# One of the eight compares of each decoded weight chunk moved from VectorE to GpSimd

### What is the reference?

```python
x = x + _L0_attn_ref(_layernorm(x, axis=-1), ...)
x = x + _L0_xattn_ref(_layernorm(x, axis=-1), ...)   # two quantized linears
x = x + _L0_ffn_ref(_layernorm(x, axis=-1), ...)

def _ghost_linear(x, idx, lut):      # HIDDEN = 512, INTER = 1376, LUT_SIZE = 16
    w = lut[idx]
    return jnp.einsum('bsh,oh->bso', x, w)
gate = _ghost_linear(x, gate_idx, lut)
up = _ghost_linear(x, up_idx, lut)
h = jax.nn.silu(gate) * up
return _ghost_linear(h, down_idx, lut)
```

### What was edited?

The compare with the constant 14, the last of each chunk's eight, is issued by GpSimd as the same tensor_scalar on the same 128 x 1024 f16 tile. It waits for the chunk's index tile and for its ring slot, as VectorE does, and has a semaphore of its own, on which TensorE waits before a chunk's last "onehot" step and ScalarE before it overwrites an index tile. VectorE does the seven others. The string MERGE is another one: it has the same 1,210 letters in the same numbers, in another order (three of its eleven lines are shown on each side).

```diff
 MERGE = (
-    "AeeAAeeweeeeeAeeeeeeeAAAAAAAeeAeAeAAeeeeeAAAAeeeemeeeemeAemeeeeeeeeeAeeAmmmemmmAAemAeeemeAmeeemewmmemmAmAAmeme"
-    "eeeAmeeeeeeemeeemeeAmememmeeeAeeeeeeeeeeAeeememeeeemmeeeemeemmeemmemeeeeemmmwmmemmeeemweeeeeewweeeeeeeeeeeeeeB"
-    "eeeeeeeeBeBeeeeeeBewBBBBBBBweeweBeeeeewBweewBeeeweeeeeeweeBeeeeeeeeBeeBenwweeeBneeeeweeeeeeeenwwwneeweeeeeBeen"
...
+    "AAAeAAAAAAeAeAAAAeAeeeeeAAeAAmeeeAmeeeeewAAmmemmmmeAeAeeeeemeeemeemeeeeeeemAmeeeeeAAmmAAeeeememeeeemeeeeeemmee"
+    "eAeeeeemeeeeememAmmemeeeeeeeeeeemweeeAeAeeeemeeeememmeeeememmeeeemmmeeememmeeemmeeeemeweemeeeemeeewwweeeeeeeBw"
+    "eeweBeBeeeBewwBwBBBBBBwweeeeeBweBeeewBBwBeeeBeeeeeeeeeweenBeeeeeewweweeeweeeeenwwweeeeeweneeweenwneeeeeeBBnwww"
...
@@ -296,6 +296,7 @@
         diag_ready, compact_ready, onehot_ready, onehot_used, half_ready = (
             sem("diag_ready"), sem("compact_ready"), sem("onehot_ready"), sem("onehot_used"), sem("half_ready"))
         id16_ready = sem("id16_ready")
+        last_ready = sem("last_ready")
         weight_hi, weight_lo = sem("weight_hi"), sem("weight_lo")
         x_in = [sem(f"x_in_{m}") for m in range(TILES)]
         xnat_in, side_in, ctx_in = sem("xnat_in"), sem("side_in"), sem("ctx_in")
@@ -507,6 +508,13 @@
                     rsqrt_rows(1, 2 * b + 1)
                 elif kind == "stats3":
                     rsqrt_rows(1, 2 * b + 2)
+                elif kind == "onehot" and m == GROUPS - 1:
+                    g = GROUPS * b + m
+                    pool.wait_ge(compact_ready, b + 1)
+                    if g >= RING:
+                        pool.wait_ge(onehot_used, g - RING + 1)
+                    nc.gpsimd.tensor_scalar(onehots[:, g % RING, 1, :], onehot_src[:, b % 2, :], float(LUT - 2), None,
+                                            ALU.is_equal).then_inc(last_ready, 1)
                 elif kind == "length":
                     pool.wait_ge(n2_ready, n)
                     nc.gpsimd.tensor_tensor(rn[:], rn[:], mhalf[:], ALU.pow).then_inc(rn_ready, 1)
@@ -572,6 +580,7 @@
                     act.wait_ge(onehot_idx[b % 2], onehot_loads(b))
                     if b >= 2:
                         act.wait_ge(onehot_ready, GROUPS * (b - 1))
+                        act.wait_ge(last_ready, b - 1)
                     words, halves = onehot_words(b), onehot_src[:, b % 2, :].rearrange("p (a n) -> p a n", a=2)
                     if b < GU_CHUNKS:
                         words = words.rearrange("p (k a n) -> p a k n", k=KD, a=2)
@@ -734,7 +743,7 @@
                         dve.wait_ge(compact_ready, b + 1)
                     if g >= RING:
                         dve.wait_ge(onehot_used, g - RING + 1)
-                    for v in range(2):
+                    for v in range(1 if m == GROUPS - 1 else 2):
                         last = V.tensor_scalar(onehots[:, g % RING, v, :], onehot_src[:, b % 2, :], float(2 * (2 * m + v)), None, ALU.is_equal)
                     last.then_inc(onehot_ready, 1)
                 elif kind == "stats":
@@ -922,6 +931,8 @@
                         pe.wait_ge(diag_ready, 7)
                         pe.wait_ge(id16_ready, 1)
                     pe.wait_ge(onehot_ready, g + 1)
+                    if m == GROUPS - 1:
+                        pe.wait_ge(last_ready, b + 1)
                     if m == 0 and b:
                         pe.wait_ge(weight_hi, 2 * b - 1)
                         pe.wait_ge(weight_lo, 2 * b - 1)
```

More of the change, by code:

```diff
@@ L51 @@
 MERGE = (
-    "AeeAAeeweeeeeAeeeeeeeAAAAAAAeeAeAeAAeeeeeAAAAeeeemeeeemeAemeeeeeeeeeAeeAmmmemmmAAemAeeemeAmeeemewmmemmAmAAmeme"
-    "eeeAmeeeeeeemeeemeeAmememmeeeAeeeeeeeeeeAeeememeeeemmeeeemeemmeemmemeeeeemmmwmmemmeeemweeeeeewweeeeeeeeeeeeeeB"
-    "eeeeeeeeBeBeeeeeeBewBBBBBBBweeweBeeeeewBweewBeeeweeeeeeweeBeeeeeeeeBeeBenwweeeBneeeeweeeeeeeenwwwneeweeeeeBeen"
-    "BwewnwwnnwneBeBBneeeeBwwnwweewenwwwnwwnenwneeBwwBwBeeweeeeenewweeeeeeeeBnnneeeeewweBewwennwewnenBeeeneeeewewee"
-    "neeeeeweeeewewweeeenweeBwewnwneeeeeeweeeeeeeeeenwwnenxeeenwnenwewenwwewwewnwnnwxnxwnnwwwnwnwwwwfxxxffxffffCfxf"
@@ L57 @@
[L57 to L61, removed]
@@ L62 @@
-    "zzhzzhhhhhzhzhhhzzhzhhzzhzhzzhzhzhzhzhzzzzzhzzzhzzzzzzzzhhzhhhhzzzzhzzzzhhiiiiiiiiiiiiiiiiiiiiiiiiiiiiiiiiiiii"
+    "AAAeAAAAAAeAeAAAAeAeeeeeAAeAAmeeeAmeeeeewAAmmemmmmeAeAeeeeemeeemeemeeeeeeemAmeeeeeAAmmAAeeeememeeeemeeeeeemmee"
+    "eAeeeeemeeeeememAmmemeeeeeeeeeeemweeeAeAeeeemeeeememmeeeememmeeeemmmeeememmeeemmeeeemeweemeeeemeeewwweeeeeeeBw"
+    "eeweBeBeeeBewwBwBBBBBBwweeeeeBweBeeewBBwBeeeBeeeeeeeeeweenBeeeeeewweweeeweeeeenwwweeeeeweneeweenwneeeeeeBBnwww"
+    "wnnnweeBBeweenwneeeenwBeeeeneeeeeBweBnnwwwnweneweewweeeweewneeeeewweeeeBeweeewBeeeeeeewweneeeeeBeweeeeeeneeeBw"
@@ new lines @@
+    "neennBnwwwwwwweneeneeeeeeeeweeneeeeeweBenneeeenneeewneeenneneewwwnwwewxewnwnwnxenwxnnwnwwnwwxwxwwxCffffCfCffxf"
+    "ffCCCxCffCxffxCxCfCxfxCffxCfxCfffxCfffffCxfxCxxffffCoxCxxfxfoxffoxxoxxfxxxxofxfoxCxxxfxoxfffxxffffxffxxxoffCxx"
+    "xCofCfxxoxxCxfooffofffxxffxCoxxfxfoxoofxoxCCxfxooxxxfxoofxxffCCoxxCoffxxffCoofofooxooxfooxxxxyoofooooooyyoooyy"
+    "yffffyffyyygDggyggDyggDygygDgggyDDDgDDDDggygyyDyDgyggDyggDyDyyDgyyygggDgpDgpDpypgygyyyygggyyyyppgpypygDyDpgyyy"
+    "gyyDpypDgDgppgpyypyDyDppggpggygpgyDDpyyyygpggpgpyypDyypyygppgDggyyygggppppgygyggypgppyygpygypgppypzpyypggygyyp"
@@ L63 @@
+    "yppzzygzzggggyzzggggzzggzzzzgggzgghzzhhhzhhzhzhhhhzhhhhhzhzhhzhhzzzhhzzhhhhhhzzzzzhzzhzzzhhhhhzzzhzhhhzhzhzhhh"
+    "hhhhhzzzzhhzhhhhzhhzhhhzzhhzzhzhzzhzzzzhzhzhzzzzzzzzhhhhhhzzhzhhzzhzzzhhhhiiiiiiiiiiiiiiiiiiiiiiiiiiiiiiiiiiii"
     "iiiiiiiiiiiiiiiiiiiiiiiiiiiiiiiiiiiiiiiiiiiiiii")
```

### Where does the old version spend its time?

How to read it: one execution, slowest core, us unless ns; L and a number is a source line. 1 busy time by engine, 2 the same in 40 slices (tenths; PEclk the granted TensorE clock), 3 DMA queues, 4 the chain that set the end, 5 groups by cost and what they waited for, 6 DMA issues and landing times.

```text
span 805.4 us, 13053 instructions
## 1 busy us (share of the span) xinstructions
PE 738.9 (92%) x5400; PEld 358.0 (44%) x5400; DVE 514.1 (64%) x912; ACT 325.7 (40%) x502; POOL 181.6 (23%) x123
## 2 busy tenths in 40 slices
PE   2688979779997998999999899999999998999988
PEld 0334434243443454555555354555454454444433
DVE  5656676789899996867784568667745756521101
ACT  3655463765647844443322153324122332122200
POOL 1035300130333002154430123445002211012210
PEclk9999999999999999999999999999999999999999
DMA  9632235442423243120034420202152010410011
GB/s 281 176 74 73 53 92 158 131 112 72 118 67 93 98 154 110 58 68 9 16 103 167 161 59 11 66 11 62 71 156 93 1 53 27 148 36 1 0 50 56
DMA packets 71065, 67.32 MB, mean 84 GB/s; under 512 B 22681, under 2 KB 47770, under 8 KB 71006
## 3 DMA queue, kind: packets, MB, share of 16 engines
q1 hardware_dynamic: 71006, 66.49, 27.8%
HBM read 51.80 MB, written 14.68 MB: 83 GB/s over the span
## 4 chain that ended last, share of the span: by engine, by line
PE 74%; DVE 12%; issue 6%; ACT 3%; DMA 2%; POOL 1%; SPq 0%; POOLq 0%; DVEq 0%; ACTq 0%
PE cb L907 36%; PE fb L907 18%; DVE dec L738 5%; PE cb L929 4%; PE cb L941 3%; PE fb L974 2%; PE qb L1042 2%; PE fb L990 2%; PE fb L981 2%; DMA xa<-xperm 2%; PE qb L1024 1%; DVE statsa L743 1%; PE qb L912 1%; PE qb L1051 1%; PE fb L964 1%
## 5 line engine op out<-in xcount | busy, mean ns | idle before, releaser
L907 PE MATMUL cb<-down,hT 128*128 128x512 f16 (+1 forms) x462 | 106.9, 388 | 5.0 <-POOL hT L528 5.0
L929 PE MATMUL cb<-dec 128*128 128x512 f16 x264 | 76.4, 415 | 33.4 <-DVE dec L738 30.4
L512 POOL TENSOR_TENSOR rn<-rn,mhalf 128x24 f32<-128x24 f32 x16 | 71.9, 4495 | 143.1 <-DVE rn L757 142.8
L738 DVE TENSOR_SCALAR dec<-onehot_src 128x1024 f16<-128x1024 f16 x264 | 93.6, 427 | 10.1 <-PE cb L941 9.0
L907 PE MATMUL cb<-x3T,gate_h 128*128 128x512 f16 (+1 forms) x312 | 94.0, 383 | 5.4 <-DVE sil L892 3.5
L907 PE MATMUL cb<-x3T,up_h 128*128 128x512 f16 (+1 forms) x312 | 92.8, 379 | 0.0
L528 POOL TENSOR_TENSOR hT<-sil,hT 128x512 f16<-128x512 f32 (+1 forms) x44 | 53.1, 1208 | 169.7 <-ACT hT L565 169.7
L907 PE MATMUL fb<-wqkv_h,xnT 128*128 128x512 f16 x256 | 82.9, 385 | 0.0
L907 PEld LDWEIGHTS cb<-down,hT 128*128 128x128 f16 (+1 forms) x462 | 45.5, 100 | 60.2 <-POOL hT L528 5.7
L941 PE MATMUL cb<-dec 128*128 128x512 f16 x264 | 65.2, 387 | 3.8 <-ACT gate_l L593 3.8
L565 ACT ACTIVATE hT<-sil 128x512 f16<-128x512 f32 (+1 forms) x44 | 27.7, 629 | 85.7 <-DVE sil L887 85.7
(11 more groups left out here) (170 smaller groups left out, 1195.8 us busy)
## 6 DMA issues: line engine op xcount, KB each, us to landing
sil<-gidx SPq DMA_DIRECT2D x20, 256.0 KB, 3.9
dec<-uidx SPq DMA_DIRECT2D x20, 256.0 KB, 4.0
xa<-xperm SPq DMA_DIRECT2D x16, 256.0 KB, 4.7
xa<-xnat SPq DMA_DIRECT2D x4, 1024.0 KB, 6.2
x_dram<-xa SPq DMA_DIRECT2D x16, 256.0 KB, 2.7
sil<-x_dram SPq DMA_DIRECT2D x16, 256.0 KB, 2.8
out<-sil SPq DMA_DIRECT2D x16, 256.0 KB, 2.1
dec<-sideT SPq DMA_DIRECT2D x3, 1024.0 KB, 5.3
```

Source lines behind the costliest of these rows:

```text
L512: nc.gpsimd.tensor_tensor(rn[:], rn[:], mhalf[:], ALU.pow).then_inc(rn_ready, 1)
L738: last = V.tensor_scalar(onehots[:, g % RING, v, :], onehot_src[:, b % 2, :], float(2 * (2 * m + v)), None, ALU.is_equal)
L907: last = T.matmul(dst, a, b, start=start and n == 1, stop=stop and n == total)
L929: last = T.matmul(cb[:, 0, :], table[:, 2 * m + v, :], onehots[:, g % RING, v, 0:DEC], start=m + v == 0, stop=2 * m + v == PAIRS - 1)
```

### What were the times without the change?

| | before |
|---|---|
| median of 3 runs | 805.04 us (802.39 to 805.25) |
| the profiled execution | 807.22 us, span 805.4 us |
| TensorE busy | 738.9 us (92%) |
| VectorE busy | 514.1 us (64%) |
| ScalarE busy | 325.7 us (40%) |
| GpSimd busy | 181.6 us (23%) |
| TensorE busy from 0 to 350 us | 295.4 us |
| compares of VectorE | 264, 12.8 to about 289 us |

### Did it help?

New time over old: 1.037, so slower.

| | before | after |
|---|---|---|
| median | 803.71 us (4 runs, 800.38 to 805.25) | 834.18 us (4 runs, 833.05 to 837.15) |
| after over before | | 1.037 (95% interval 1.0339 to 1.0402) |
| span of the profiled execution | 805.4 us | 831.4 us |

The kernel became 3.7% slower, about 30 us. TensorE's busy time hardly moved (738.9 and 740.1 us over the spans), so nearly all of the loss is idle time of TensorE. First the page of the changed kernel: the chain that ended last by engine and by line, then groups of instructions with busy us, mean ns, idle before and its releaser.

The account below looks back on a forecast made before the run. The prediction took VectorE as the fuller engine during feed-forward weight decoding, in the first 290 us, with TensorE having gaps. It summed 805.0 - 5 (saved compares) + 2 (disturbance) = 802 us, 8 times in 10 between 791 and 814.

Parts of the forecast that it names:

- What bounds the stretch: First 290 us, weight decoding: VectorE is the fuller engine (48.0 us busy of 50); closing a TensorE gap moves the end equally.
- What VectorE saves: VectorE loses 33 of 264 compares, 14.1 us of busy time; an eighth of their 40 us on the chain, 5 us.
- The cost of GpSimd's compare: GpSimd gains 33 compares of 1024 elements, estimated at 1.0 to 1.5 us each from a fill at 0.9 ns an element.
- Hidden if it starts with them: In each chunk, GpSimd's compare is hidden next to VectorE's seven, about 2.5 us, if it starts with them.
- The engines' disturbance: VectorE's seven compares beside GpSimd lose 0.1 to 0.3 us per chunk: 3 to 10 us busy, 1 to 3.5 on the path.
- The order "counted as nothing": At the start, two first chunks move behind the first preparation: TensorE starts later, first projection earlier; counted as nothing.
- The other side: GpSimd's compare blocks VectorE's or delays attention's powers and multiplies: 0.25 us on 33 chunks, 813 us; slower by over 0.5%: 0.26.

### Why was the prediction wrong?

**The main cause.** GpSimd's compare takes 3.08 us, six to seven of VectorE's. It costs the kernel in two ways at once. It keeps VectorE from its own compares: with the compare repeated by GpSimd into a tile that nobody reads, in the old order, the kernel took 827.4 us against 804.5, and the same 264 compares of VectorE took 121.2 us instead of 93.6. With small powers of the same length in its place it took 810.7 us. And it is the last link of each chunk: with TensorE waiting for those powers, without the compare's traffic, the kernel took 828.5 us. Each alone is enough for most of the loss; both together, with VectorE's work left whole, gave 835.4 us. In the old order that is 5 us for the busy queue, 18 for the traffic and 20 for the wait, less 12 by which the two overlap, less 8 for the compares saved: 23 us. The 12 and the 8 were read off so that this sum meets the runs with both costs (31 us) and with the change in the old order (23 us), so its coming out proves nothing; two other numbers bear on it. The saving measured by itself, without traffic and wait, was 7 us. And the new order measured alone cost 8 us, which makes 31, where the changed kernel lost 30.

**What bounds the stretch.** The prediction said that the change acts while the weights are decoded, that VectorE is the fuller engine there, and that a gap of TensorE moves the end by its length. That held: TensorE lost 26.15 us of work in the first 450 us, and the spans of the two profiled executions differ by 26.0.

**What VectorE saves.** The prediction took 5 us, an eighth of the compares' share of the chain. With the saved compare as the only difference it was 7 us (without traffic and wait) and 8 us (with both). The right kind of step, a little small.

**The cost of GpSimd's compare.** This step failed. It was estimated at 1.0 to 1.5 us from the fill of 1,536 f16 elements in 1.38 us, 0.9 ns an element. A fill reads nothing. The compare took 3.08 us on average and 2.77 at the shortest, 2.7 ns an element. GpSimd's f32 multiply of 384 elements, at about 1.0 us, was at 2.6 ns an element and stood in the same trace; it would have given 2.7 us. The Trainium skill says in "GPSIMD Engine Reference", section 4.1, of elementwise work that GpSimd is about twice as slow as VectorE with two inputs and that one input runs at roughly line rate. Here one f16 input took as long per element as two of f32, and the compare took about seven times the 0.42 us of VectorE's; the measurement decides.

**"Hidden if it starts with them."** This step failed too. The compare cannot start with VectorE's. Its ring slot is the last of a chunk to come free; 26 of 33 compares were released by the products that free it, while VectorE begins with the first slots, in one turn 1.8 us earlier. Even beside VectorE's seven compares of 2.5 us, 3.08 us with a later start is often the last to end. TensorE waited for it 13 times, 14.3 us in all. In the old order TensorE waited 17.1 us for it. A second tile for it there, which takes that bond away, cut this wait to 1.1 us but brought only about 4 us (824.2 against 827.5 us), since VectorE stayed held up: TensorE waited 44.5 us for its compares, 30.4 in the kernel before.

**The engines' disturbance.** The mechanism was named, the size was not right: in the sum this term stood at 2 us, and the traffic cost 18. The prediction gave 0.1 to 0.3 us per chunk, 3 to 10 us of busy time, from one VectorE add that took 0.43 us "alone" and 0.71 us beside a GpSimd multiply. The first of the two was not alone either; it began at 226.95 us, inside a power of GpSimd:

```profile
224.22 4.16 POOL L512 TENSOR_TENSOR rn<-rn,mhalf 128x24 f32<-128x24 f32 x1 [7.11 <-DVE rn L757]
```

So those rows show a small power that disturbs nothing and a multiply that does. The compares themselves had a nearer row in the same trace: two of the 264 took 1.22 and 1.23 us instead of 0.42, both beside that multiply. At 0.8 us lost once per chunk, that row gives an estimate of 26 us. In the changed kernel VectorE's compares took 87 ns more each, over 231 of them 20 us or 0.6 us per chunk. That ate all of the 14.1 us saved: VectorE's compares went from 93.6 to 103.2 us. It comes in lumps: 25 compares took over 1 us instead of 0.42. That this traffic and not the mere presence of work in GpSimd's queue does it, the run with powers in the compare's place shows: there VectorE's compares took 429 ns. The Trainium skill tells in "SBUF — State Buffer", section "Who interferes with whom", that VectorE's tensor_scalar in a 2-port mode, and VectorE instructions with two SBUF inputs beside a GpSimd instruction that reads SBUF, contend with GpSimd for a shared pair of ports. The traces agree on who is hit, if the compares run in such a mode, which no row names: the compares, and with GpSimd's compare repeated unused an f32 add of 1.66 us instead of 0.96. The page also says that the later one is blocked for the whole instruction. In that same run the longest compare of VectorE took 1.30 us, though GpSimd's took 2.77 or more, so a compare of VectorE was held for less than a microsecond at a time; the measurement decides.

**The order "counted as nothing".** This step failed too. It cost 8 us: with the new order alone the kernel took 812.6 us. The prediction weighed TensorE's later start against an earlier first projection and called it even. The projection did come earlier (its first product at 27.6 us instead of 32.4), but TensorE had less to do before it: with the new order alone it was busy for 23.48 us of the first 50 instead of 28.32. These 5 us are most of the 8; where the rest arises stays open.

**The other side.** The way to slower that the prediction named, GpSimd's compare blocking VectorE's or standing before the powers and multiplies that attention waits for, came in part: 18 us for the first, 0.55 us on each of 33 chunks, and about 5 us for the second, where the prediction had 0.25 us a chunk for both, 8 us. TensorE's wait for a compare that comes last, 20 us by itself, and the order were not in it, and with them the time fell outside the stated range.

### What carries over to other kernels?

Before an operation is moved to GpSimd, take its cost per element from an operation in the trace that also reads its input, not from a fill, and add what it does to VectorE while it runs, from a row in which the very instructions of VectorE that will run beside it meet such work: here 14.1 us taken from VectorE came back as 20 us of slowed compares. A piece that is given to a slower engine must not be the one whose buffer comes free last and whose result is awaited first; and when two costs each suffice to set the pace, taking one away shows little, so test them one by one from the clean side. A change in the order of steps that comes along with a change of engine is a change of its own and wants its own run.

### What did the runs show of the hardware?

- GpSimd's f16 compare of 128 x 1024 took 2.77 to 3.96 us in the changed kernel, VectorE's 0.38 to 0.42 when undisturbed.
- With all eight compares on VectorE and the last one repeated by GpSimd unused, GpSimd's compare took up to 5.68 us (counted in the trace) and VectorE's up to 1.30 us. Neither stops the other for good: within the 5.31 us of one run of eight compares, GpSimd's compare of 2.88 us began and ended.
- GpSimd's powers of four columns, put in the compare's place, took 1.00 us at the shortest and 1.09 in the median, also beside VectorE's compares, which kept to a median of 0.42 us and a mean of 0.43. But three of the 99 took 2.62, 3.96 and 4.71 us, each beside six to eight compares and a tensor_scalar of VectorE on f32, so even tiny work of GpSimd is at times held. How the two engines take turns inside an instruction stays open.
- A compare of VectorE can also be held by GpSimd's f32 multiply of 384 elements: 1.22 and 1.23 us instead of 0.42 in the kernel before.
